# Causal attention: products two to four rounds earlier, and no unread matmuls in rounds that hold products

**Profile.** How to read it: one execution, slowest core, us unless ns; L and a number is a source line. 1 busy time by engine, 2 the same in 40 slices (tenths; PEclk the granted TensorE clock), 3 DMA queues, 4 the chain that set the end, 5 groups by cost and what they waited for, 6 DMA issues and landing times.

```text
span 890.6 us, 21924 instructions
## 1 busy us (share of the span) xinstructions
PE 751.6 (84%) x8080; PEld 582.3 (65%) x8080; DVE 523.7 (59%) x1506; ACT 395.5 (44%) x740; POOL 398.5 (45%) x369
## 2 busy tenths in 40 slices
PE   3999968999999969899738895699979999538984
PEld 3887855666666648788626774477757777427774
DVE  6788866777776437888723432666646556423341
ACT  4445424777777634444213432265545554013331
POOL 3542142666666737246531322144434455422444
PEclk9999986999999858999958998799979996559998
DMA  8211930000000011100011111000000000112221
GB/s 285 83 49 49 374 102 1 3 1 3 0 0 2 1 73 48 48 24 13 28 66 28 40 40 57 16 2 3 3 4 2 3 3 2 71 33 30 35 35 11
DMA packets 20225, 37.21 MB, mean 42 GB/s; under 512 B 5033, under 2 KB 15026, under 8 KB 19618
## 3 DMA queue, kind: packets, MB, share of 16 engines
q1 hardware_dynamic: 14464, 29.44, 9.9%
q0 software_dynamic: 5072, 4.68, 2.6%
q10 hardware_dynamic: 594, 1.78, 0.5%
HBM read 30.16 MB, written 14.63 MB: 50 GB/s over the span
## 4 chain that ended last, share of the span: by engine, by line
PE 64%; DVE 16%; issue 8%; ACT 7%; DMA 2%; POOL 1%; POOLq 0%; DVEq 0%; SPq 0%; ACTq 0%
PE PS L1588 6%; PE PS L1488 5%; PE PS L1390 5%; PE PS L1391 4%; PE PS L1392 4%; PE PS L1595 4%; PE PS L1828 4%; DVE big L1361 3%; PE PS L1679 3%; PE PS L1675 3%; PE PS L1617 3%; ACT big L882 3%; PE PS L1830 3%; PE PS L1829 3%; PE PS L1623 2%
## 5 line engine op out<-in xcount | busy, mean ns | idle before, releaser
L647 POOL TENSOR_TENSOR big<-stage,big 128x512 f16<-128x512 f32 x160 | 183.8, 1165 | 132.1 <-ACT stage L821 132.0
L817 ACT ACTIVATE big<-PS 128x512 f16<-128x512 f32 x160 | 96.2, 601 | 38.2 <-PE PS L1652 23.8
L1217 DVE TENSOR_REDUCE mpad<-PS 128x4 f16<-128x512 f32 x96 | 66.7, 697 | 69.5 <-PE PS L1623 56.9
L821 ACT ACTIVATE stage<-PS 128x512 f32<-128x512 f32 x160 | 96.6, 604 | 2.9 <-POOL big L647 2.9
L1588 PE MATMUL PS<-masksb,identb 128*128 128x512 bf16 x256 | 90.5, 400 | 4.6 <-ACT stage L821 1.6
L1488 PE MATMUL PS<-w,big 128*128 128x128 f32 x576 | 80.2, 283 | 11.8 <-DVE big L1113 11.5
L1488 PEld LDWEIGHTS PS<-w,big 128*128 128x128 f32 x576 | 72.4, 193 | 21.6 <-DVE big L1113 16.4
L803 ACT ACTIVATE stage<-PS 128x512 f16<-128x512 f32 x64 | 38.8, 607 | 106.4 <-PE PS L1392 57.2
L1075 DVE SCALAR_TENSOR_TENSOR residual<-PS,cw,residual 128x128 f32<-128x128 f32 x288 | 80.5, 342 | 4.5 <-PE PS L1488 4.5
L764 ACT ACTIVATE big<-PS,b 128x512 f32<-128x512 f32 x72 | 49.3, 684 | 68.3 <-PE PS L1392 68.2
L1361 DVE TENSOR_TENSOR big<-PS,big 128x512 f32<-128x512 f32 x46 | 31.8, 691 | 81.0 <-ACT big L882 81.0
(11 more groups left out here) (251 smaller groups left out, 1797.4 us busy)
## 6 DMA issues: line engine op xcount, KB each, us to landing
xs_dram<-in_c_zero SPq DMA_DIRECT2D x8, 1032.0 KB, 20.7
stage<-in_w SPq DMA_DIRECT2D x8, 512.0 KB, 3.5
last_row<-in_w_last SPq DMA_DIRECT2D x8, 512.0 KB, 3.5
q<-xs_dram SPq DMA_DIRECT2D x46, 64.5 KB
v<-in_w SPq DMA_DIRECT2D x1, 2048.0 KB, 8.2
big<-in_wqk SPq DMA_DIRECT2D x2, 512.0 KB, 5.3
out_x<-residual SPq DMA_DIRECT2D x1, 1024.0 KB, 4.0
stage<-in_w ACTq DMA_DIRECT2D x1, 896.0 KB, 9.1
```

The lines of the kernel that those rows point to most:

```text
L647: pool.tensor_tensor(prob16[1][:, at_r, :, :], prob[:, r % 2, :, :], prob16[0][:, at_r, :, :], ALU.subtract).then_inc(s["pl"], 1)
L817: act.activation(prob16[0][:, (NR * par + r) % 8, :, :], sc, ACT.Exp)
L821: act.activation(prob[:, r % 2, :, :], sc, ACT.Exp).then_inc(s["pf"], 1)
L1217: dve.tensor_reduce(dst, PS[:, r % 2, :].rearrange("p (g k) -> p g k", g=G), AX.X, ALU.max, negate=True).then_inc(s["mx"], 1)
```

**Timings so far.**

| | before |
|---|---|
| median of 3 runs | 899.9 us (899.48 to 900.55) |
| the profiled execution's own time | 892.43 us |
| its span | 890.6 us |
| TensorE matmul busy | 751.6 us, 84% of the span |
| VectorE / ScalarE / GpSimd busy | 523.7 / 395.5 / 398.5 us |
| chain that ended last, by engine | TensorE 64%, VectorE 16%, issue 8%, ScalarE 7% |
| matmuls of `fill` (line 1595) | 304, 54.0 us busy |

**Task.**

```python
# A0: 16 heads of 8
att = jnp.einsum('bhtd,bhsd->bhts', q, k) / jnp.sqrt(D) + alibi_causal_mask
y = jnp.einsum('bhts,bhsd->bhtd', jax.nn.softmax(att, axis=-1), v)
y = y.reshape(B, T, C) @ W_proj + b_proj
...
# A1: chunks of 64 queries, 127 keys each, band mask
scores = jnp.where(band, jnp.einsum('bhncd,bhnld->bhncl', qc, kb) / np.sqrt(d), -jnp.inf)
o = jnp.einsum('bhncl,bhnld->bhncd', jax.nn.softmax(scores, axis=-1), vb)
return o @ Wout.T + bout
```

**Change tried.** In A0 the two product blocks of `nn` go from the ends of rounds 9 and 11 to the ends of rounds 5 and 8; the low part of the turned input that they read (VectorE) goes from round 5 to 3, the projection of `prev` from 3 to 2, its addition to the residual from 6 to 4, and ScalarE's copy of the first block (`high`) from round 10 to 9. In both attentions `fill` is left out in a round that holds a product block: two of ten such rounds in A0, two of six in A1, in the six steps of each layer that have both `now` and `nn`.

```diff
-PLACES = {"A0": dict(low=5, project=3, add=6, turn=6, join=10, products=(9, 11), high=(10, 11)),
+PLACES = {"A0": dict(low=3, project=2, add=4, turn=6, join=10, products=(5, 8), high=(9, 11)),
           "A1": dict(low=1, project=2, add=3, turn=4, join=6, products=(3, 5), high=(5, 6))}
...
                         for r in range(NR):
-                            if now and r >= 2:
+                            if now and r >= 2 and not (nn and r in place["products"]):
                                 fill()
```

**Predicted.** TensorE was taken to bound both attentions, so removing unread matmuls should save time: -3.6 us from A1 and about -0.3 us from A0, 899.9 - 3.9 = 896.0 us, range 892.8 to 899.3 us.

**After the run.** The kernel now needs 1.4% less time.

The changed kernel took 0.9862 of the time of before (95% interval 0.9824 to 0.9899): 899.7 us became 884.9 to 888.5 us, median 886.7 us, in three executions. Executions that took longer at a lower clock (one here, 916.25 us) are left out of this and every later ratio. The changed kernel is 12.4 us faster (9.1 to 15.8), three times what was forecast. The profiled execution took 884.92 us, its span is 883.1 us.

The account below looks back on a forecast made before the run.

Parts of the forecast that it names:

- A1's steps: In A1, three unread matmuls delay the next mask matmul by 0.30 us; two rounds in six steps save 3.6 us.
- A0's unread matmuls: In A0, two unread matmuls cost an estimated 0.20 us per round; two rounds in six steps save 2.4 us.
- The loss at the end of A0's step: Moving the second product block uncovers 1.05 us; 0.61 us is absorbed, 0.44 us delays the next value product, 2.6 us total.
- The prediction's two terms for A0: In A0, 2.4 us saved by unread matmuls against 2.6 us lost at step ends; expected about -0.3 us through more even work.
- The slow stretch of A1: At 640 to 660 us, clock 0.76; one more such stretch would lose about 8.3 us, ending near 904.3 us; slower: 0.11.

**Why the prediction was wrong.**

The forecast was 896.0 us (892.8 to 899.3), 3.9 us faster; 886.7 us were measured, 12.4 us faster. The direction was right; the size was not, and three of its steps explain that. A step of an attention is one turn of its pipeline (12 rounds in A0, 8 in A1); the unread matmuls are those of `fill`.

**A1's steps: right.** Three unread matmuls hold back the next mask by 0.30 us; two rounds in six steps were to give 3.6 us. Measured: 21.92 to 21.33 us a step, six times 0.59 us, 3.5 us.

**A0's unread matmuls: mis-sized.** The prediction gave each of the two rounds 0.20 us, the matmuls' own time, and 2.4 us for six steps. That holds in a round where a mask matmul on all 128 rows follows: with the old places and the unread matmuls left out in the two rounds 9 and 11 of A0, its step fell by 0.39 us. In round 8 no mask follows. There the unread matmuls were all that stood between two batches of score matmuls on 32 rows each, and without them the batches run side by side. With round 8 alone cleared in the kernel before, the step fell by 0.58 us; with round 8 alone put back into the changed kernel, it rose by 0.61 us. So six steps gave 3.5 us where 1.2 us were counted. The Trainium skill, page "TensorEngine Tiling (Array Packing)", section "Key Properties", says that different tiles of the array can load and multiply in parallel, and that a change of tiling mode drains TensorE. The trace agrees with the first: without the two unread matmuls, matmuls on different groups of 32 rows start 0.01 to 0.02 us apart (246.15, 246.17, 246.18 us), and masks to weighted values took 0.88 us instead of 1.49 us. How much of the 0.61 us between is a drain, no run shows.

**The loss at the end of A0's step: it did not come.** The second product block had covered VectorE's work there for 1.05 us; 0.61 us of VectorE's waiting was to absorb part, the other 0.44 us to come out at the value product, 2.6 us in six steps. With the moves alone the step took 22.21 us instead of 22.28 us, so nothing was lost. What failed is that the prediction took VectorE's own work in that chain as fixed. From VectorE's reciprocal to the value product it took 241.96 - 238.99 = 2.97 us before and 235.23 - 232.60 = 2.63 us after (265.75 - 263.12 = 2.63 us with the moves alone), 0.34 us less, because the normalisation between them fell to a moment when GpSimd was sooner done (the rows are in the last section). The waiting and this make 0.61 + 0.34 = 0.95 of the 1.05 us. The prediction's two terms for A0 add up to a loss of 0.2 us; it took a gain of 0.3 us instead because ScalarE's and GpSimd's work would be spread more evenly, and gave no row for that.

**The slow stretch of A1: read as the clock's doing, and in the trace it was the largest single part.** The prediction saw 640 to 660 us (TensorE 15.34 us busy, clock 0.76) only as a sample of what a falling clock might cost, and as the way to a slower kernel. In fact TensorE stopped there for 4.66 us at the second pass through A1's loop, and during the stop the clock fell to half, 7.8 us in all. After the change the stop is gone, because TensorE's list is shorter. With eight unread matmuls added in A0's lead-in, where they cost no step anything, the stop came back (4.39 us), so the place of the loop's instructions decides whether it comes. That kernel was also 9.6 us slower than the changed kernel on the same chip; its trace is of a longer execution than the three compared, so how much of the 9.6 us the stop makes is not shown. That instructions have to be fetched is borne out by the instruction queue: 64 or 65 packets in the five kernels with the stop, 55 in both that lack it. Before, two packets moved as the stop began (16 GB/s from 647 to 649 us), none started from 649 us to its end at 652 us, and the pass went on loading (six packets from 660 to 700 us). After, the same pass moved nothing (637.5 to 684 us). The Trainium skill, page "Runtime: NRT & Kernel Launch", section "Instruction fetch mechanics", says that a taken branch whose target is not in the window of loaded instructions stalls execution until its page is fetched. The trace agrees in that the stop stands at the loop's jump back, 3.3 to 4.7 us long, with the two packets at its start. The Trainium skill, in the same section of that page, puts the window at two pages. Here the measurement differs and decides: after the change the whole second pass ran without a packet, where before the change 40 us of it took six.

**The sum.** A0's steps 5.2 us (round 8 3.5, the other round 1.2, the moves 0.4), A1's steps 3.5 us, the stop 7.8 us: 16.5 us. Measured were 12.4 us (9.1 to 15.8) in the first comparison and 18.7 us (14.7 to 22.7) in a second one on another chip. In the trace of the first, the clock was also at half at the end of A1: the last step before the drain took 25.61 us instead of 18.62 us, 7.0 us more. In the second trace of the same kernel it took 18.62 us. That this makes the first difference the smaller one is likely and not shown, as one execution of each was traced; up to A0's first reciprocal alone the two traces of the changed kernel differ by 172.44 - 168.30 = 4.1 us. Why the clock falls early in some executions and not in others stays open; it also fell in A1 without any stop, in the kernel with the old places and fewer unread matmuls.

The main cause of the 12.4 us is thus two things of about equal weight in the traces that lie outside the moves: fewer unread matmuls in the steps (8.3 us, 3.5 of it from the one round in which they kept two batches apart) and the stop at A1's loop that a shorter list of TensorE avoided (7.8 us in the trace before). The first is shown by taking the unread matmuls out of one round and putting them back; that the second hangs on the length of the list is shown by adding and removing eight matmuls, its share of the 12.4 us is not. The moves themselves gave 0.4 us in A0's steps; what they did is to bring round 8 among the rounds that are cleared.

**What to carry to other kernels.**

Price a matmul by what stands on its two sides, not by its own length: two on all 128 rows between two batches on 32 rows cost 0.6 us where the same pair elsewhere cost 0.2 us. An idle time of TensorE that waits for nothing at the start of a pass through a loop belonged here to the place of the code; move the code by a few instructions, look whether that pass moves instruction packets, and only then put such a stretch down to the clock or to chance. And compare a change in the length of the code with a kernel of the same length, or the stop is booked to the wrong cause.

**What the runs showed of the hardware.**

Sixteen of TensorE's instructions (eight matmuls with their weight loads) put ahead of a loop brought a stop of 4.39 us inside it, once in its four steps; A0's loop, built alike, had no such stop in any trace, and before the change its second pass moved nothing (length, TensorE busy and instructions, clock, share and GB/s of the transfers):

```profile
220.00:260.00 40.00, 39.55 (x612) 1.00 0.00 0
```

VectorE's normalisation of 128x127 f32, 0.33 us in the second of each pair, took longer in the first, beside GpSimd. Timelines of GpSimd and VectorE before:

```profile
238.63 2.29 POOL L647 TENSOR_TENSOR big<-stage,big 128x512 f16<-128x512 f32 x2 [1.57 <-ACT stage L821]
...
239.72 1.28 DVE L1195 TENSOR_SCALAR xn<-residual,mv,rstd 128x127 f32 x1
```

and after:

```profile
233.01 1.17 POOL L647 TENSOR_TENSOR big<-stage,big 128x512 f16<-128x512 f32 x1
233.33 0.93 DVE L1195 TENSOR_SCALAR xn<-residual,mv,rstd 128x127 f32 x1
```

In both the first normalisation ended within 0.1 us of the end of GpSimd's two subtractions (before at 241.00 and 240.92 us, after at 234.26 and 234.18 us), so it took 1.28 us or 0.93 us by how long GpSimd still had to run. The Trainium skill, page "SBUF — State Buffer", section "SBUF: two separate sides", says that the pair of ports that VectorE and GpSimd share is an exclusive lock, held for a whole instruction, where VectorE's instruction is of a kind that needs it. The trace agrees by these ends; whether this instruction needs the shared pair, no run shows.
